# Storing three weight matrices transposed in HBM: quantizing without transposes on the chip

## The edit

w1, w2 and w3 are handed to the program transposed, a rearrangement of the inputs done on the host ahead of the launch. The quantizing jobs no longer transpose: their eight TensorE transposes and the copy out of PSUM are gone, the subtraction writes the store's staging tile directly, and a load buffer is free again after the second comparison. A store writes rows of up to 1024 adjacent bf16 (2 KB in HBM), where it wrote eight pieces of 128 (256 B) per partition. The comparisons of a job are no longer issued one job ahead. Tiling along the other axis gives 96 + 96 + 88 = 280 jobs (32 of half width) where there were 88 + 88 + 96 = 272 (16 of half width), with the same bytes; the steps per stage are as before, so 56 jobs are left behind the projection where 48 were. The mean-absolute-value pass takes the same new tiles. In chunk 1's projection the weight slabs go through two buffers where they went through three.

```diff
@@ -140,9 +140,9 @@
     wqkv = nc.dram_tensor("wqkv", [D, QKV], F32, kind="ExternalInput")
     wout = nc.dram_tensor("wout", [D, D], F32, kind="ExternalInput")
     bout = nc.dram_tensor("bout", [128, KD], F32, kind="ExternalInput")
-    w1 = nc.dram_tensor("w1", [FF, D], F32, kind="ExternalInput")
-    w2 = nc.dram_tensor("w2", [FF, D], F32, kind="ExternalInput")
-    w3 = nc.dram_tensor("w3", [D, FF], F32, kind="ExternalInput")
+    w1 = nc.dram_tensor("w1", [D, FF], F32, kind="ExternalInput")
+    w2 = nc.dram_tensor("w2", [D, FF], F32, kind="ExternalInput")
+    w3 = nc.dram_tensor("w3", [FF, D], F32, kind="ExternalInput")
     ident_in = nc.dram_tensor("ident", [128, 128], BF16, kind="ExternalInput")
     mask_in = nc.dram_tensor("mask01", [128, 512], BF16, kind="ExternalInput")
     y_out = nc.dram_tensor("y", [T, D], F32, kind="ExternalOutput")
@@ -494,20 +494,14 @@
         if m == (MQKV - 1 if wbscr.name.startswith("wqkvb") else KD - 1):
             b.produced("wst_done_" + wbscr.name[:4] + "_0", (f"{pref}0", b.pc[f"{pref}0"]))
             b.produced("wst_done_" + wbscr.name[:4] + "_1", (f"{pref}1", b.pc[f"{pref}1"]))
-        return wslab, wsb[:, sl * D:(sl + 1) * D]
     else:
-        sl = m % 3 if wbscr.name.startswith("woutb") else m % 2
-        aps = (wsb[:, 0:D], wsb[:, D:2 * D], ctx["ytokB"][:, 0:D])
-        wslab = ("wsb", sl) if sl < 2 else ("ytokB", 0)
-        if sl == 2:
-            b.wait_free("sync", "vg")
         b.wait_free("sync", wslab)
         b.wait_ready("sync", "wst_done_" + wbscr.name[:4] + "_0")
         b.wait_ready("sync", "wst_done_" + wbscr.name[:4] + "_1")
-        m_l = b.emit("sync", lambda e, d=aps[sl], s=wbscr[m, :, :]:
+        m_l = b.emit("sync", lambda e, d=wsb[:, sl * D:(sl + 1) * D], s=wbscr[m, :, :]:
                      e.dma_start(out=d, in_=s), inc=f"dWb{sl}", inc_k=16)
         b.produced(wslab, m_l)
-        return wslab, aps[sl]
+    return wslab, sl
 
...
@@ -810,12 +804,12 @@
 def _gamma_init(b, ctx):
     jobs = []
     for wi, wt in enumerate(("w1", "w2")):
-        for s in range(MFF):
-            for hh in range(2):
-                jobs.append((wi, wt, s, hh * 1024, 1024))
-    for s in range(KD):
-        for p0 in range(0, FF, 1024):
-            jobs.append((2, "w3", s, p0, min(1024, FF - p0)))
+        for s in range(KD):
+            for p0 in range(0, FF, 1024):
+                jobs.append((wi, wt, s, p0, min(1024, FF - p0)))
+    for s in range(MFF):
+        for hh in range(2):
+            jobs.append((2, "w3", s, hh * 1024, 1024))
     ctx["_gjobs"] = jobs
     ctx["_gidx"] = 0
...
@@ -903,21 +897,21 @@
 def _quant_init(b, ctx):
     jobs = []
     for g in range(3):
+        gend = min(2048 * (g + 1), FF)
         for wi, wn, qn in ((0, "w1", "qw1T"), (1, "w2", "qw2T")):
-            lo, hi = 16 * g, min(16 * (g + 1), MFF)
-            for si in range(lo, hi):
-                for hh in range(2):
-                    last = (si == hi - 1 and hh == 1)
-                    jobs.append((wi, ctx[wn], ctx[qn], si, hh * 1024, 1024,
+            for si in range(KD):
+                for p0 in range(2048 * g, gend, 1024):
+                    w = min(1024, gend - p0)
+                    last = (si == KD - 1 and p0 + w == gend)
+                    jobs.append((wi, ctx[wn], ctx[qn], si, p0, w,
                                  (wi, g) if last else None))
-    for si in range(KD):
-        for p0 in range(0, FF, 1024):
-            last = (si == KD - 1 and p0 + 1024 >= FF)
-            jobs.append((2, ctx["w3"], ctx["qw3T"], si, p0, min(1024, FF - p0),
+    for si in range(MFF):
+        for hh in range(2):
+            last = (si == MFF - 1 and hh == 1)
+            jobs.append((2, ctx["w3"], ctx["qw3T"], si, hh * 1024, 1024,
                          (2, 0) if last else None))
     ctx["_qjobs"] = jobs
     ctx["_qidx"] = 0
-    ctx["_qcmp"] = 0
     ctx["_qin"] = 0
 
 
@@ -926,49 +920,23 @@
     jobs = ctx.get("_qjobs")
     if not jobs:
         return
-    wsf, xstg, xcst, hgam, ttok, ident = (
-        ctx[k] for k in ("wsf", "xstg", "xcst", "hgam", "ttok", "ident"))
-    slots = [(wsf[:, 0:1024], ctx["wsfq0"], ("wsf", 0)),
-             (wsf[:, 1024:2048], ctx["wsfq1"], ("wsf", 1)),
-             (xstg[:, 0:1024], ctx["xstq0"], ("xstg", 0)),
-             (xstg[:, 1024:2048], ctx["xstq1"], ("xstg", 1))]
-    banks = ((ctx["pta"][:, :], ("ptbank", 0)), (ctx["ptb"][:, :], ("ptbank", 1)))
+    wsf, xstg, xcst, hgam, ttok = (
+        ctx[k] for k in ("wsf", "xstg", "xcst", "hgam", "ttok"))
+    slots = [(wsf[:, 0:1024], ("wsf", 0)),
+             (wsf[:, 1024:2048], ("wsf", 1)),
+             (xstg[:, 0:1024], ("xstg", 0)),
+             (xstg[:, 1024:2048], ("xstg", 1))]
     N = len(jobs)
 
     def emit_in(j):
         wi_, wsrc_, _qd, si_, p0_, width_, _g = jobs[j]
-        sap_, _o, fsl_ = slots[j % 4]
+        sap_, fsl_ = slots[j % 4]
         b.wait_free("gpsimd", fsl_)
         m = b.emit("gpsimd", lambda e, d=sap_[:, 0:width_],
                    s_=wsrc_[si_ * 128:(si_ + 1) * 128, p0_:p0_ + width_]:
                    e.dma_start(out=d, in_=s_), inc=f"dQf{j % 4}", inc_k=16)
         b.produced(fsl_, m)
 
-    def emit_cmp(j):
-        wi_, _w, _qd, _si, _p0, width_, _g = jobs[j]
-        sap_, oap_, fsl_ = slots[j % 4]
-        b.wait_ready("vector", fsl_)
-        b.wait_ready("vector", ("hgam", wi_))
-        b.wait_free("vector", ("xcst",))
-        b.wait_free("vector", ("xq", 0))
-        m_s = b.emit("vector", lambda e, d=xcst[:, 0:width_],
-                     s_=sap_[:, 0:width_], hg=hgam[:, wi_:wi_ + 1]:
-                     nc.vector.tensor_scalar(d, s_, hg, None, ALU.is_gt), inc="sV")
-        b.produced(("xq", 0), m_s)
-        b.wait_free("vector", ("xq", 1))
-        m_g = b.emit("vector", lambda e, d=xcst[:, 1024:1024 + width_],
-                     s_=sap_[:, 0:width_], nhg=hgam[:, 4 + wi_:5 + wi_]:
-                     nc.vector.tensor_scalar(d, s_, nhg, None, ALU.is_lt), inc="sV")
-        b.produced(("xq", 1), m_g)
-        b.wait_ready("vector", ("xq", 0))
-        b.wait_ready("vector", ("xq", 1))
-        m_q = b.emit("vector", lambda e, d=oap_[:, 0:width_],
-                     a=xcst[:, 0:width_], gg=xcst[:, 1024:1024 + width_]:
-                     nc.vector.tensor_sub(d, a, gg), inc="sV")
-        b.consumed(("xq", 0), m_q)
-        b.consumed(("xq", 1), m_q)
-        b.produced(("qsub", j), m_q)
-
     def pump_in(limit):
         while ctx["_qin"] < min(limit, N):
             emit_in(ctx["_qin"])
@@ -979,42 +947,38 @@
         if idx >= N:
             return
         pump_in(idx + 4)
-        while ctx["_qcmp"] < min(idx + 2, N):
-            emit_cmp(ctx["_qcmp"])
-            ctx["_qcmp"] += 1
         ctx["_qidx"] = idx + 1
         wi, wsrc, qdstT, si, p0, width, grp = jobs[idx]
-        sap, oap, fsl = slots[idx % 4]
-        nk = width // 128
-        k0 = p0 // 128
-        pbank, pkey = banks[idx % 2]
-        b.wait_free("tensor", pkey)
-        b.wait_ready("tensor", ("qsub", idx))
-        b.wait_ready("tensor", "consts")
-        mt = None
-        for kk in range(nk):
-            mt = b.emit("tensor", lambda e, p=pbank[:, kk * 128:(kk + 1) * 128],
-                        s_=oap[:, kk * 128:(kk + 1) * 128], idn=ident[:]:
-                        nc.tensor.transpose(p, s_, idn),
-                        inc="sT" if kk == nk - 1 else None)
-        b.produced(pkey, mt)
-        b.consumed(fsl, mt)
-        b.consumed(("qsub", idx), mt)
-        esl = ("ttok", idx % 2)
-        b.wait_free("vector", esl)
-        b.wait_ready("vector", pkey)
-        m_e = b.emit("vector", lambda e, d=ttok[:, (idx % 2) * D:(idx % 2) * D + width],
-                     s_=pbank[:, 0:width]: nc.vector.tensor_copy(d, s_), inc="sV")
-        b.consumed(pkey, m_e)
-        b.produced(esl, m_e)
-        b.wait_ready("gpsimd", esl)
-        dstT = qdstT.rearrange("(k p) m -> p k m", p=128)
-        m_w = b.emit("gpsimd", lambda e,
-                     d=dstT[:, k0:k0 + nk, si * 128:(si + 1) * 128],
-                     s_=ttok[:, (idx % 2) * D:(idx % 2) * D + width].rearrange(
-                         "p (k f) -> p k f", k=nk):
+        sap, fsl = slots[idx % 4]
+        b.wait_ready("vector", fsl)
+        b.wait_ready("vector", ("hgam", wi))
+        b.wait_free("vector", ("xcst",))
+        b.wait_free("vector", ("xq", 0))
+        m_s = b.emit("vector", lambda e, d=xcst[:, 0:width],
+                     s_=sap[:, 0:width], hg=hgam[:, wi:wi + 1]:
+                     nc.vector.tensor_scalar(d, s_, hg, None, ALU.is_gt), inc="sV")
+        b.produced(("xq", 0), m_s)
+        b.wait_free("vector", ("xq", 1))
+        m_g = b.emit("vector", lambda e, d=xcst[:, 1024:1024 + width],
+                     s_=sap[:, 0:width], nhg=hgam[:, 4 + wi:5 + wi]:
+                     nc.vector.tensor_scalar(d, s_, nhg, None, ALU.is_lt), inc="sV")
+        b.produced(("xq", 1), m_g)
+        b.consumed(fsl, m_g)
```

(31 more changed lines are left out.)

## The program it belongs to

```python
def quantize(w):
    gamma = jnp.mean(jnp.abs(w))
    return jnp.clip(jnp.round(w / (gamma + 1e-8)), -1.0, 1.0)

# x: (4, 4096, 2048) f32; W_qkv: (2048, 6144); W_out: (2048, 2048)
# w1, w2: (5632, 2048); w3: (2048, 5632)
h = layernorm(x)
q, k, v = split(h @ W_qkv)               # 16 heads of 128
s = einsum('bshd,bsHd->bshH', q, k) / sqrt(128)   # among the heads of one token
a = einsum('bshH,bsHd->bshd', softmax(s), v)
x = x + layernorm(a @ W_out + b_out)
h = layernorm(x)
hidden = sigmoid(h @ quantize(w1).T) * (h @ quantize(w2).T)
x = x + layernorm(hidden @ quantize(w3).T)
```

## Baseline

| | us |
|---|---|
| median of the two timed runs | 5119.34 (5013.7 and 5224.98) |
| the profiled execution | 4934.16 |
| its span, slowest core | 4932.6 |
| PE busy | 3273.1 (66%) |
| DVE busy | 1509.3 (31%) |
| ACT busy | 1062.6 (22%) |
| POOL busy | 711.8 (14%) |

### Profiler output for the unedited kernel

How to read it: one execution, slowest core, us unless ns; L and a number is a source line. 1 busy time by engine, 2 the same in 40 slices (tenths; PEclk the granted TensorE clock), 3 DMA queues, 4 the chain that set the end, 5 groups by cost and what they waited for, 6 DMA issues and landing times.

```text
span 4932.6 us, 46552 instructions; the slowest of 8 cores (4906.1 to 4932.6 us)
## 1 busy us (share of the span) xinstructions
PE 3273.1 (66%) x15676; PEld 1568.0 (32%) x15948; DVE 1509.3 (31%) x2623; ACT 1062.6 (22%) x1173; POOL 711.8 (14%) x1037
## 2 busy tenths in 40 slices
PE   2777811352399943474228787888975788887993
PEld 1333311121244433332103333333432333333441
DVE  3111122215666698855750000000012000000004
ACT  1666655531155522200000000000000000000000
POOL 1111111221143344433400000000000000000000
PEclk9888755676699955596559898999987899898996
DMA  7888845695388876768741212126443212212445
GB/s 141 252 255 248 251 150 166 206 295 165 123 260 257 255 204 198 203 199 198 198 119 52 69 51 68 52 58 116 88 123 111 68 52 59 61 52 68 94 87 153
DMA packets 734760, 718.41 MB, mean 146 GB/s; under 512 B 307776, under 2 KB 619200, under 8 KB 732352
## 3 DMA queue, kind: packets, MB, share of 16 engines
q0 software_dynamic: 120592, 438.37, 29.6%
q10 hardware_dynamic: 368768, 151.02, 12.7%
q1 hardware_dynamic: 245168, 126.03, 10.2%
HBM read 545.43 MB, written 157.29 MB: 142 GB/s over the span
## 4 chain that ended last, share of the span: by engine, by line
PE 48%; DMA 28%; DVE 12%; issue 7%; ACT 3%; ACTq 1%; SPq 1%; DVEq 0%; POOL 0%; POOLq 0%
PE pbig L1119 20%; PE pbig L1197 9%; DMA wsf<-wqkv 9%; PE pscore L1119 6%; DMA xstg<-w 4%; PE pbig L722 4%; DMA wsf<-w 3%; PE pbig L536 3%; PE pscore L1197 3%; DMA wsf<-wout 3%; DVE stats L376 3%; DMA bandw2b<-qw2T 2%; DMA bandw2a<-qw2T 2%; DVE xcst L956 1%; DVE xcst L961 1%
## 5 line engine op out<-in xcount | busy, mean ns | idle before, releaser
L536 PE MATMUL pbig<-t1f,wsb 128*128 128x512 bf16 x2995 | 744.9, 409 | 126.0 <-DVE wsb L486 113.8
L536 PEld LDWEIGHTS pbig<-t1f,wsb 128*128 128x128 bf16 x3072 | 314.5, 104 | 535.6 <-issue 271.5
L1197 PE MATMUL pbig<-hid,band 128*128 128x512 bf16 x2068 | 460.3, 381 | 24.5 <-DMA band<-qw3T 22.2
L1147 DVE TENSOR_TENSOR hid<-sigst,pbig 128x512 bf16<-128x512 bf16 x88 | 60.5, 688 | 1235.7 <-PE pbig L1119 1235.7
L1119 PE MATMUL pbig<-t1f,bandw1a 128*128 128x512 bf16 x1381 | 310.4, 383 | 174.2 <-DMA bandw1a<-qw1T 172.8
L1130 ACT ACTIVATE sigst<-pbig 128x512 bf16<-128x512 f32 x176 | 105.1, 597 | 1422.0 <-PE pbig L1119 1422.0
L1217 POOL DMA_DIRECT2D yscr<-ttok x64 | 34.6, 541 | 2200.1 <-issue 1645.6
L1119 PE MATMUL pbig<-t1f,bandw1b 128*128 128x512 bf16 x1380 | 305.8, 379 | 1.5
L1119 PE MATMUL pbig<-t1f,bandw2b 128*128 128x512 bf16 x692 | 207.6, 463 | 138.2 <-DMA bandw2b<-qw2T 136.8
L1197 PEld LDWEIGHTS pbig<-hid,band 128*128 128x128 bf16 x2112 | 207.5, 98 | 275.0 <-issue 28.8
L722 PE MATMUL pbig<-t1f,wsb 128*128 128x512 bf16 x843 | 227.9, 433 | 92.3 <-DVE wsb L486 86.7
(11 more groups left out here) (102 smaller groups left out, 4153.6 us busy)
## 6 DMA issues: line engine op xcount, KB each, us to landing
xstg<-w POOLq DMA_DIRECT2D x231, 512.0 KB, 6.3
wsf<-w POOLq DMA_DIRECT2D x128, 512.0 KB, 6.1
ttf<-w POOLq DMA_DIRECT2D x102, 512.0 KB, 8.7
wsf<-wqkv SPq DMA_DIRECT2D x192, 256.0 KB, 7.5
band<-qw3T ACTq DMA_DIRECT2D x128, 352.0 KB, 5.9
xcF<-w POOLq DMA_DIRECT2D x51, 512.0 KB, 9.1
wqkvb<-wsb POOLq DMA_DIRECT2D x48, 512.0 KB, 6.9
wsb<-wqkvb SPq DMA_DIRECT2D x48, 512.0 KB, 5.7
```

The source lines that it names most:

```text
L536: nc.tensor.matmul(p, w, r, start=st, stop=sp),
L1147: nc.vector.tensor_mul(d, a, p), inc="sV")
L1197: nc.tensor.matmul(p, w, r, start=st, stop=sp),
```

## Forecast, written ahead of the run

It took TensorE to bound chunk 1's QKV and VectorE its attention, with leftover jobs at DMA share 0.87. Savings 65 + 45 + 30 + 10 = 150 us, off the lower timed run with some scatter, gave 4840 us, range 4690 to 4990.

## On the chip

The kernel now needs 3.1% less time.

The changed kernel is faster by 3%: the ratio of its time to that of the kernel before is 0.9694, with a 95% interval of 0.9657 to 0.9731. The median of its 11 runs is 4999.38 us (4769.59 to 5125.16), that of ten runs of the kernel before 5202.49 us (4919.96 to 5325.68).

A forecast was written before the change was run, and what follows sets the result against it.

The forecast's parts named there:

- the base: Whole kernel: the lower of timed runs scattering from 5013.7 to 5224.98 us, from which 150 us were taken to give 4840 us.
- its four terms: Chunk 1's savings: QKV 65, attention 45, projection 30 and leftover 10 us, in sum 150 us, 3% of 4934 us profiled.
- QKV: 65 us forecast: Chunk 1's QKV: TensorE, nearly full, loses its transposes; 435 us falls to 370 us, with DMA pressed, saving 65 us.
- Attention: 45 us forecast: Chunk 1's attention: VectorE loses copies worth 66 us at most; part returns as waits for loads, saving 45 us.
- Leftover: 10 us saved by forecast: Jobs behind chunk 1's projection: 56 for 48, but 2 KB store rows lift the rate above 205 GB/s, saving 10 us.
- Projection: 30 us forecast: Chunk 1's projection: matmuls no longer stall behind transposes, two slab buffers giving some back, saving 30 us.
- The other side: Chunk 1: unchanged bytes limit, savings become waits for loads; about 4920 us profiled, 5010 timed; chance of within 2% 0.24.

## Review

### Why the prediction was right about the change and wrong about the time

**The main cause.** The kernel became 3% faster because the quantizing jobs no longer put eight transposes into TensorE's queue and a copy out of PSUM into VectorE's. With the whole old job put back, and the new tiling, long store rows and two slab buffers kept, the span (mean of one die's four cores) was 4895.1 us, against 4910.3 us before the change and 4750.8 us after it: 144.3 of the 159.5 us were gone. The old job also holds its load buffer longer and compares one job ahead, and what these two are worth alone was not measured. With the transposes alone put back it was 4843.1 us, with one more VectorE operation of about the copy's length per job 4850.9 us. The two prices, 92.3 and 100.1 us, add up to more than the whole job's 144.3, so how the gain divides between the engines is not settled to better than some 50 us; that each is a large part of it is.

**The predicted time: the step that failed is the base.** The prediction took the lower of two timed runs of the kernel before, 5013.7 us, subtracted 150 us and allowed some scatter: 4840 us, 4690 to 4990. The median of ten runs of before was 5202.49 us, and that of the changed kernel's 11 runs 4999.38 us, above the range. Two runs 211 us apart did not say where their median lies, and the range stood on the lower one. From the median of the ten runs the same 150 us lead to 5052.5 us, 1.1% above the measured time. The size of the change was right: 150 us forecast, 153.2 us between the two profiled spans, 3.06% by the ratio where 3% was said. In part that is luck. Two of its four terms were far off, attention by 35.7 us too little and the leftover by 30.3 us too much, and they cancel because the same work moved from one to the other.

**QKV: 65 us forecast, 55.5 measured.** The forecast let QKV fall from 435 to 370 us. Both ends were too long, and the errors nearly cancel. Before the change QKV took 398.5 us, since the window of 435 us reached into attention. After it QKV took 343.0 us, near to its 342.3 us of matmuls, because the pressure on DMA that was to hold it at 370 us did not show: DMA went from 249 GB/s before to 293 GB/s and the matmuls waited 5.3 us for slabs. That TensorE was full of transposes there was right. They cost mainly their own time; the 66.0 us of waiting for VectorE that the prediction put beside them are a sum over all stages, and in QKV TensorE waited 12 to 17 us (cores 0 to 3 and 6). With the transposes alone put back, TensorE waited 0.3 us and QKV took 378.0 us; with the whole old job put back it took 382.2 us. The last 16.3 us are not explained.

**Attention: 45 us forecast, 80.7 measured.** VectorE was rightly taken for the limit: one more VectorE operation per job made attention 69.2 us longer. What was missed is that 32 of the 280 new jobs are half as wide and that all 32 fall into attention. Its 96 jobs carry 80 full widths (of 1024 columns) where they carried 95. With the steps' shares counted in columns, so that attention carried 96 full widths, it took 337.0 us, which is 36.5 us under the 373.5 us of before and near the forecast; the other 44.2 us are work that moved out. How much of the 36.5 us is the copy alone stays open: stores in 256 B pieces made attention 20.4 us longer, and the transposes alone 11.4 us.

**Leftover: 10 us saved by forecast, 20.3 us lost.** This is where the moved work went. The prediction counted 56 jobs for 48; in full widths it is 56 for 44, since 8 of the old 48 were half as wide. The rate did rise, from 211 to 246 GB/s as means over the four cores, but 12 more full widths cost more. The forecast credited the higher rate to the long store rows; with stores in 256 B pieces the leftover took 215.5 us, only 7.7 us more than with long rows (48 of its 56 jobs in pieces). With the shares counted in columns, 40 full jobs took 160.2 us: between the two runs 16 jobs cost 47.6 us, 3.0 us each. In the changed kernel's leftover the DMA engines' time went as follows (DMA queues of core 1 from 2095 to 2290 us: packets, MB, share of 16 engines' time; q0 is GpSimd's queue):

```profile
q0 software_dynamic: 12164, 42.69, 73.0%
q1 hardware_dynamic: 21047, 5.24, 21.1%
...
xstg<-w POOLq DMA_DIRECT2D x28, 512.0 KB, 6.5
qw3T<-ttok POOLq DMA_DIRECT2D x54, 256.0 KB, 4.9
wsf<-w POOLq DMA_DIRECT2D x26, 512.0 KB, 6.2
t1f<-act2scr SPq DMA_TRANSPOSE x15, 8.5
ytokB<-yscr SPq DMA_TRANSPOSE x2, 14.0
```

The engines are nearly full (0.93), and a fifth of their time goes to the DMA transposes that load the FFN's input, and the first of the residual stage's, at the same moment. VectorE's longest wait is for its staging tile's store (core 1, 2092 to 2299 us):

```profile
DVE ttok L973 <- DMA qw3T<-ttok: 75.2, 39, 7.5
```

That DMA's rate sets the leftover's length is not shown. VectorE's 125.18 us of work and these 75.2 us of waiting fill it as well, and with one more VectorE operation per job the share stayed at 0.91 while the rate fell to 213 GB/s. Whether more than two staging tiles would shorten it was not tried.

**Projection: 30 us forecast, 39.4 measured.** Right in its reason, that the matmuls stall behind transposes: with the transposes alone put back it took 176.0 us, 5.8 us longer than before the change, and TensorE stood 40.4 us before them until VectorE had subtracted. The lost third slab buffer, named as a price, shows as 6.3 to 14.4 us of waiting for slabs on the four cores; it was not put back by itself.

**The other side.** The prediction's strongest rival was that the unchanged bytes turn the engines' savings into waits for loads. That did not happen in QKV or projection, where DMA had room up to 293 GB/s, nor in attention, which VectorE bounds. For the leftover it stays open. Moving 16 full widths from the leftover into attention changed the span by 10.1 us only; a full width cost 2.8 us in the one and 3.0 us in the other.

The Trainium skill's page "TensorE: Matmul & The Clock Gate", Part 4 (PE-mode transpose), says that a TensorE transpose goes to PSUM, so that a VectorE copy must follow, and that one took about 275 ns in a kernel. This case's traces agree: 265 ns per transpose and a copy of 686 ns per job before the change.

### What to carry to other kernels

A side task that is woven into other stages can cost more than its busy time, since its instructions wait in program order in the queue of the stage's limiting engine. In the projection the transposes held up matmuls that did not need them: put back alone they cost 45.2 us, and TensorE stood still for 40.4 us. In QKV, where VectorE was done in time, they cost only their own time, 35.0 us. When a change alters tile shapes, recount the work of each stage in bytes or columns and not in jobs, since a schedule that counts jobs moves work between stages without saying so. Before a time is forecast from few runs that lie 4% apart, forecast the ratio, and give the time the whole width of the runs.

### What the runs showed of the hardware that was not expected

Writing a store in 256 B pieces instead of 2 KB rows made GpSimd's issue of it go from 551 to 1209 ns, but left QKV's DMA rate at 285 GB/s beside 293 and the whole kernel only 18.3 us (0.4%) longer; attention alone became 20.4 us longer. The Trainium skill's page "DMA: Bandwidth & Descriptors", Specifications, gives 512 B as the least transfer for line rate; here stores below it, one third of the jobs' bytes beside long loads, cost little.

The DMA transposes that run beside the leftover jobs took 21.1% of the DMA engines' time for 5.24 MB, where plain copies took 73.0% for 42.69 MB: 4.0% per MB against 1.7%, over twice as much.
